# Counting edge units one chunk at a time, and naming, loading and summing earlier at the tiles that are summed by kind, in a relational graph network on one core

**Profile.** One profiled execution on the slowest core, in us unless ns is written; L12 is line 12 of the kernel. 1 busy time (PEld: TensorE's weight loads), 2 busy tenths in 40 slices (PEclk: granted clock), 3 DMA queues, 4 the chain that ended last, 5 costly groups with the idle time before them and its releaser, 6 DMA issues.

```text
span 5850.5 us, 96950 instructions
## 1 busy us (share of the span) xinstructions
PE 4986.4 (85%) x16394; PEld 2957.2 (51%) x16395; DVE 2248.1 (38%) x5169; ACT 506.8 (9%) x1506; POOL 3911.8 (67%) x4072
## 2 busy tenths in 40 slices
PE   7999888888899999867899999988767778988665
PEld 4555544444455555444555555555444444555444
DVE  5121355555565565522333333344322222233333
ACT  2222100000000000000000000000000011111111
POOL 1554577766567776477777566577677776776776
PEclk9999989999899999988999999999988898999877
DMA  5554444444455555445666677555555565666443
GB/s 184 175 174 163 132 133 142 161 157 151 142 179 180 175 187 169 163 145 161 180 191 206 183 216 207 173 163 173 150 145 153 162 189 162 203 204 180 117 122 106
DMA packets 619556, 974.13 MB, mean 167 GB/s; under 512 B 198081, under 2 KB 443469, under 8 KB 619469
## 3 DMA queue, kind: packets, MB, share of 16 engines
q0 software_dynamic: 195072, 532.94, 31.5%
q10 hardware_dynamic: 410612, 428.87, 22.0%
q1 hardware_dynamic: 13785, 11.32, 0.6%
HBM read 728.76 MB, written 244.03 MB: 166 GB/s over the span
## 4 chain that ended last, share of the span: by engine, by line
PE 48%; POOL 22%; issue 15%; DMA 5%; DVE 4%; DVEq 3%; ACTq 2%; ACT 1%; POOLq 0%; SPq 0%
POOL gath L484 22%; PE bank L1183 21%; PE bank L1123 13%; PE bank L1282 8%; DMA gath<-ytab,rowslot 4%; PE bank L1251 3%; PE bank L1116 2%; DVE key_hot L986 1%; PE bank L1263 1%; DMA gath<-in_x,rowslot 1%; DVEq L984 1%; DVEq L343 1%; DVEq L374 1%; DVE low_hot L984 0%; PE bank L1102 0%
## 5 line engine op out<-in xcount | busy, mean ns | idle before, releaser
L484 POOL DMA_INDIRECT gath<-ytab,rowslot x3744 | 3603.1, 962 | 1547.7 <-issue 1095.5
L1183 PE MATMUL bank<-gath,hot 128*128 x9328 | 2573.5, 425 | 596.8 <-SPq L462 504.9
L1183 PEld LDWEIGHTS bank<-gath,hot 128*128 128x128 f32 x9328 | 1854.7, 209 | 1288.2 <-issue 1024.2
L875 DVE SCALAR_TENSOR_TENSOR hot<-node_no,base,dst_t 128x256 f32<-128x256 f32 x2142 | 1022.2, 486 | 1798.5 <-PE bank L1183 1754.9
L1123 PE MATMUL bank<-w_sb,h_t 128*128 128x512 f32 x2352 | 1037.0, 594 | 0.0
L1282 PE MATMUL bank<-dense 128*128 128x512 f32 x1568 | 705.0, 604 | 37.8 <-DMA dense<-htab 37.8
L1123 PEld LDWEIGHTS bank<-w_sb,h_t 128*128 128x128 f32 x2352 | 448.7, 191 | 502.4 <-issue 490.9
L484 POOL DMA_INDIRECT gath<-in_x,rowslot x320 | 305.8, 956 | 368.1 <-ACT rowslot L553 280.6
L572 ACT COPY rowslot<-rows_t x936 | 181.1, 193 | 4278.5 <-PE bank L1183 3764.9
L1282 PEld LDWEIGHTS bank<-dense 128*128 128x128 f32 x1568 | 297.5, 193 | 400.1 <-issue 355.2
L1251 PE MATMUL bank<-key_hot,low_hot 128*128 x1136 | 283.0, 342 | 141.6 <-DVE key_hot L986 124.2
(11 more groups left out here) (206 smaller groups left out, 1040.8 us busy)
## 6 DMA issues: line engine op xcount, KB each, us to landing
ytab<-ystage ACTq DMA_DIRECT2D x294, 512.0 KB
gath<-ytab,rowslot POOLq DMA_INDIRECT x3744, 2.8
dense<-atab ACTq DMA_DIRECT2D x56, 1024.0 KB
atab<-dense ACTq DMA_DIRECT2D x64, 784.0 KB
dense<-atab ACTq DMA_DIRECT2D x56, 768.0 KB
dense<-htab ACTq DMA_DIRECT2D x56, 512.0 KB
dense<-htab ACTq DMA_DIRECT2D x56, 384.0 KB
rtab<-rstage ACTq DMA_DIRECT2D x147, 128.0 KB
```

What stands on the lines that cost most here:

```text
L484: pool.indirect_dma_start(out=gath[:, i, :], out_offset=None, in_=table, in_offset=bass.IndirectOffsetOnAxis(ap=rowslot[:, i:i + 1], axis= ...
L875: V.scalar_tensor_tensor(hot[:, 2 * j:2 * j + 2, :], node_no[:, :].unsqueeze(1).broadcast_to([P, 2, P]), base[:, ds(row, 1)], given[:, col ...
L1183: made = mm(acc[:, 0:D], lhsT=hot[:, i, :], rhs=gath_flat[:, ds(of[i], D)], start=False, stop=False)
```

**Timings so far.**

| what | value |
|---|---|
| median of three runs | 5857.45 us (5847.72 to 5860.13) |
| time of the profiled execution, and its span | 5852.6 us, 5850.5 us |
| TensorE matmul, busy | 4986.4 us, 85% of the span |
| GpSimd, busy | 3911.8 us, 67% |
| VectorE, busy | 2248.1 us, 38% |
| ScalarE, busy | 506.8 us, 9% |
| granted TensorE clock, mean | 0.932 of full speed |
| layer 0 with the counts of edges | about 700 to 2450 us of the span |
| layers 1 and 2 | about 2450 to 4150 and 4150 to 5850 us |

**Computes.**

```python
def _rgcn_layer(x, W, root, bias, src, dst, seg):      # seg = edge_type * N_NODES + dst
    agg = segment_sum(x[src], seg, num_segments=8 * 6250)
    agg = agg.reshape(8, 6250, -1)
    return einsum('rnd,rde->ne', agg, W) + x @ root + bias

h = x
for l in range(2):
    h = relu(_rgcn_layer(h, W[l], root[l], bias[l], ...))
h = sigmoid(_rgcn_layer(h, W[2], root[2], bias[2], ...))
out = layernorm(x + h)
```

**Modification.** Four things are changed. The counting of a unit goes chunk by chunk: the plan holds the first chunk and the exact number of chunks (at least two) and no longer pairs; TensorE's first matmul of a unit opens the bank itself, so that the matmuls with zeros that opened its two banks (392 columns each) go, and those that close them have 2 columns in place of 392. VectorE builds the one-hots of the next unit's first chunk ahead of the quads that lie between two units. The matmuls with zeros that open and close a tile's sum have 2 columns in place of 256. At the tiles that are summed by kind, ScalarE starts the load of the next block of nodes there, and in the tile after it names four quads in place of one before it turns to its transfers; VectorE finishes the sum of the tile before and only then takes the group.

```diff
...
 BPLAN = 2
-PACK = 10
+PACK = 11
+AHEAD = 4
 XNODES = 16
+SPARE = 2
 XWINDOWS = KT * P // XNODES
...
     TILE = [tiles(l) for l in range(L)]
+
+    def after_tile(l, s):
+        return l > 0 and isinstance(s, int) and s > 0 and TILE[l][s - 1] < KT
+
+    AFTER = sorted({TILE[l][s] for l in range(1, L) for s in range(T) if after_tile(l, s)})
...
-            word = eng.value_load(bplan[0:1, ds(u * BPLAN, 1)], min_val=1, max_val=CP << PACK)
-            return eng.snap((word >> PACK) << 1), eng.snap(word & ((1 << PACK) - 1))
+            word = eng.value_load(bplan[0:1, ds(u * BPLAN, 1)], min_val=2, max_val=CP << PACK)
+            return eng.snap(word >> PACK), eng.snap(word & ((1 << PACK) - 1))
...
-            def name_rows(l, t, after_one):
+            def name_rows(l, t, after_one, ahead=1):
...
-                quad(new)
-                new = act.snap(new + 2)
+                for _ in range(ahead):
+                    quad(new)
+                    new = act.snap(new + 2)
                 after_one()
...
             def item(l, s, t, kind, g, s0):
+                late = after_tile(l, s)
+
                 def after_one():
+                    if late and l == L - 1:
+                        last_steps(s - 1, TILE[l][s - 1])
                     if isinstance(s, int) and s == 0:
...
                         flush(s - 2, None)
-                    if kind == "dense":
+                    if kind == "dense" and not late:
                         load_block(l, g, s, s0, 0)
+                    if kind == "tile" and l and 2 * g + 2 < GROUPS:
+                        load_block(l, 2 * g + 2, s + 1, s + 1, 0)
...
                 else:
-                    name_rows(l, t, after_one)
+                    name_rows(l, t, after_one, AHEAD if late else 1)
                 if kind == "dense":
                     load_block(l, g, s, s0, 1)
-                if l == L - 1:
+                if l == L - 1 and kind != "tile":
                     last_steps(s, t)
...
             link(V.tensor_scalar(xv["least"][:, :], part_no[:, :], 0.0, float(XPARTS[-1]), ALU.mult, ALU.add))
-            V.tensor_scalar(v["least"][:, :], v["some"][:, :], 2.0, None, ALU.add)
+            link(V.tensor_scalar(v["least"][:, :], v["some"][:, :], 2.0, None, ALU.add))
+            for t in AFTER:
+                link(V.tensor_scalar(v["some"][:, :], part_no[:, :], float(t), float(AHEAD + 1), ALU.is_equal, ALU.mult))
+                link(V.tensor_tensor(v["least"][:, :], v["least"][:, :], v["some"][:, :], ALU.max))
             for w in range(XWINDOWS - 1):
...
             ends(near, near_lo, uv, uv["far"][:, :])
-            V.tensor_copy(ui["i0"][:, :], uv["first"][:, :])
-            link(V.tensor_copy(ui["i1"][:, :], uv["last"][:, :]))
-            V.tensor_scalar(ui["i2"][:, :], ui["i0"][:, :], 1, None, ALU.arith_shift_right)
-            link(V.tensor_scalar(ui["i3"][:, :], ui["i1"][:, :], 1, None, ALU.arith_shift_right))
-            V.tensor_copy(uv["hi"][:, :], ui["i3"][:, :])
-            link(V.tensor_copy(uv["lo"][:, :], ui["i2"][:, :]))
-            link(V.tensor_tensor(uv["many"][:, :], uv["hi"][:, :], uv["lo"][:, :], ALU.subtract))
-            link(V.tensor_scalar(counts[:, 4:5], uv["many"][:, :], 1.0, None, ALU.add))
+            link(V.tensor_tensor(uv["many"][:, :], uv["last"][:, :], uv["first"][:, :], ALU.subtract))
+            link(V.tensor_scalar(counts[:, 4:5], uv["many"][:, :], 1.0, 1.0, ALU.max, ALU.add))
...
             dve.wait_ge(sum_ready, 2)
-            V.scalar_tensor_tensor(bplan_c[:, 0:1], uv["lo"][:, :], float(1 << PACK), counts[:, 4:5], ALU.mult, ALU.add)
+            V.scalar_tensor_tensor(bplan_c[:, 0:1], uv["first"][:, :], float(1 << PACK), counts[:, 4:5], ALU.mult, ALU.add)
             V.tensor_tensor(bplan_c[:, 1:2], acc[:, 6:7], counts[:, 4:5], ALU.subtract)
...
                     builders[0][0]()
+                    builders[0][1]()
                 after_first()
                 for i in range(parts):
-                    if builders and i:
-                        builders[i][0]()
+                    if builders:
+                        if i:
+                            builders[i][1]()
+                        if i + 1 < parts:
+                            builders[i + 1][0]()
                     with dve.Fori(cut(dve, second, end, i, parts), cut(dve, second, end, i + 1, parts), 2) as g:
...
                     if builders:
-                        builders[i][1]()
+                        builders[i][2]()
...
-                def hots(k):
+                def chunk_hots(u, turn, c):
+                    slot = dve.snap(turn & (HOTS - 1))
+                    dve.wait_ge(hot_free, turn + 1)
+                    V.tensor_scalar(flat(low_hot[:, ds(slot, 1), :]), iota_16[:, 0:P],
+                                    low_t[:, column(c, 1)], None, ALU.is_equal)
+                    V.tensor_scalar(flat(key_hot[:, ds(slot, 1), :]), iota_16[:, :], unit_key[:, ds(u, 1)],
+                                    key_t[:, column(c, 1)], ALU.add, ALU.is_equal).then_inc(hots_ready, 1)
+
+                def first_hots(k):
                     u, chunk, many, past = units[k]
-                    with dve.Fori(0, many) as i:
-                        turn = dve.snap((past + i) * 2)
-                        c = dve.snap(chunk + i * 2)
-                        for j in range(2):
-                            at = dve.snap(c + j)
-                            slot = dve.snap((turn & (HOTS - 2)) + j)
-                            dve.wait_ge(hot_free, turn + (j + 1))
-                            V.tensor_scalar(flat(low_hot[:, ds(slot, 1), :]), iota_16[:, 0:P],
-                                            low_t[:, column(at, 1)], None, ALU.is_equal)
-                            V.tensor_scalar(flat(key_hot[:, ds(slot, 1), :]), iota_16[:, :], unit_key[:, ds(u, 1)],
-                                            key_t[:, column(at, 1)], ALU.add, ALU.is_equal).then_inc(pair_ready, 1)
+                    chunk_hots(u, past, chunk)
+
+                def other_hots(k):
+                    u, chunk, many, past = units[k]
+                    with dve.Fori(1, many) as i:
+                        chunk_hots(u, dve.snap(past + i), dve.snap(chunk + i))
...
-                return [(lambda k=k: hots(k), lambda k=k: keep(k)) for k in range(stages * BATCH)]
-
-            def take_group(l, kind, g):
-                if kind != "dense":
-                    return
+                return [(lambda k=k: first_hots(k), lambda k=k: other_hots(k), lambda k=k: keep(k))
+                        for k in range(stages * BATCH)]
+
+            def take_even_group(l, kind, g):
+                if kind == "dense" and g % 2 == 0:
+                    take_group(l, g)
+
+            def take_group(l, g):
                 dve.wait_ge(group_ready, (l - 1) * GROUPS + g + 1)
...
                     before()
+                    if l:
+                        take_group(l, 2 * g + 1)
                     after_first()
...
                     before()
+                    take_group(l, 2 * g + 1)
                     last_steps(s)
...
             for l in range(L - 1):
-                walk(dve, l, item, take_group)
+                walk(dve, l, item, take_even_group)
                 next_h(l, T - 1)
...
                 dve.wait_ge(y_stored[half], 16 * T * L)
-            walk(dve, L - 1, last_item, take_group)
+            walk(dve, L - 1, last_item, take_even_group)
             last_sum(T)
...
+            def open_sum():
+                mm(acc[:, D:D + SPARE], lhsT=nought[0:1, 0:P], rhs=nought[0:1, 0:SPARE], start=True, stop=False)
+
+            def close_sum():
+                return mm(acc[:, 0:SPARE], lhsT=nought[0:1, 0:P], rhs=nought[0:1, 0:SPARE], start=False, stop=True)
+
             def quad(g, before, step):
...
                             turn(w - 1)
-                        mm(acc[:, 0:D], lhsT=nought[0:1, 0:P], rhs=nought[0:1, 0:D], start=True, stop=False)
+                        open_sum()
                     with pe.Fori(cut(pe, first, end, i, XPARTS[w]), cut(pe, first, end, i + 1, XPARTS[w]), 2) as g:
                         quad(g, 2, step)
-                mm(acc[:, 0:D], lhsT=nought[0:1, 0:P], rhs=nought[0:1, 0:D], start=False, stop=True).then_inc(xsum_ready, 1)
+                close_sum().then_inc(xsum_ready, 1)
             turn(XWINDOWS - 1)
...
                         quad(g, before, step)
-                mm(acc[:, 0:D], lhsT=nought[0:1, 0:P], rhs=nought[0:1, 0:D], start=False, stop=True).then_inc(acc_ready, 1)
+                close_sum().then_inc(acc_ready, 1)
...
-                    def pair(i):
-                        turn = pe.snap((past + i) * 2)
-                        for j in range(2):
-                            slot = pe.snap((turn & (HOTS - 2)) + j)
-                            pe.wait_ge(pair_ready, turn + (j + 1))
-                            for d in range(PAIR):
```

(27 more changed lines are left out.)

**Outcome.** Faster: a run takes 3.0% less time than it did.

The changed kernel takes 5678.11 us (median of four runs, 5666.87 to 5679.22) against 5852.59 us for the kernel before in the same comparison: a ratio of 0.9697, 95% interval 0.9678 to 0.9715. That is 174 us faster, inside the forecast range, and 45 us more than the forecast sum.

The account below looks back on a forecast made before the run. GpSimd's gathers were taken as the floor in every layer, leaving only its waits to win. Gains of 85 us in layer 0, 35 at summed tiles and 10 from narrow opens and closes, together 130, gave 5728 us, between 5655 and 5800.

Parts of the forecast that it names:

- forecast range: Whole kernel: a time between 5655 and 5800 us, with 5728 us predicted; faster with 0.93, same 0.04, slower 0.03.
- forecast sum: Whole kernel: 85 us in layer 0, 35 at second summed tiles, 10 from narrow opens and closes, together 130 us.
- GpSimd's waits are what faster counting can win: Layer 0: GpSimd's gathers set a floor, 1559 of 1750 us; only its 168 us of waits for named rows can go.
- About 128 visits go: Layer 0: of 568 chunk visits about 440 stay; the rest save some 95 us on the TensorE and VectorE lockstep.
- The opening and closing matmuls bring 35 us: Layer 0 units: these matmuls lose about 110 of 132 us, but VectorE's one-hots take much of it, leaving 35 us.
- such loops: Counting of units: loops of one chunk could cost VectorE more than the visits saved; part of the 5890 us case.
- the way to a slower time: Unit boundaries: early one-hots delay the quads' own, TensorE waiting 0.77 us at 81 boundaries; with one-chunk loops, 5890 us; slower 0.03.
- The deduction for GpSimd's floor: Layer 0: where four units share a tile GpSimd is already close to its floor, so 130 us is cut to 85.
- Summed tiles, 35 us: Layers 1 and 2: sixteen gathers named ahead win about 35 of 43 us at second summed tiles; first ones nothing if GpSimd lags.
- 10 us for narrow opens and closes: Tiles' sums: narrower opening and closing matmuls bring perhaps 10 us more.
- the 130 us ahead of the deduction: Layer 0: some 95 us of visits and 35 us of opening and closing matmuls, before the cut to 85 us.

**Why the prediction was right in its direction and range, and where its sum was wrong.**

The main cause of the gain: counting the edges in exact chunks takes 126 of 568 visits off the lockstep of VectorE and TensorE in layer 0. That lockstep had kept TensorE from freeing slots, and so ScalarE from naming rows for GpSimd. With the units rounded out to whole pairs again, and all else changed, the kernel took 5807.86 us against 5678.11 us: 132 us by the ratios, three quarters of the whole gain, and GpSimd's waits for named rows in layer 0 were 175.1 us in place of 35.5.

**GpSimd's waits are what faster counting can win: right.** The prediction read 168 us of waits for named rows in layer 0 as all that there was to win. They fell to 35.5 us, and layer 1 began 127 us earlier. With all of the change but the counting the waits were 155.8 us and layer 1 began 14 us earlier, so the counting itself won 120 us of waits and 113 us of time there.

**About 128 visits go: right, but their price was too low.** The trace after shows 442 visits for the estimated 440 (a unit was rounded out at both of its ends, on average by one chunk in all). The prediction priced a visit at 0.68 us of TensorE, twice the mean of 342 ns, and at the 0.77 us of its two one-hots, some 95 us for 128 visits. The 0.68 us is a wrong reading: the two matmuls overlap, and the 568 visits kept TensorE busy for 283.0 us, 0.50 us each. Put back, the 126 visits cost 132 us, 1.05 us each: their matmuls are busy for 71 us more, 0.56 us each, and the waits before them grew from 110 to 170 us, 0.48 us each. In a loop of one chunk a turn is not just its longest instruction.

**The opening and closing matmuls bring 35 us: wrong, they bring next to nothing.** Put back alone, they cost 5 us, inside the interval, though they are 131 us of busy time, and layer 0 lasts 14 us longer with them. TensorE had waits that they fill: with them its idle time before the quads and the visits of layer 0 fell from 220 to 140 us.

**A price that the sum did not have: the loop.** Whole pairs, matmuls with zeros of 392 columns and late one-hots in a loop of one chunk took 5844.4 us; the same in the old loop over pairs, beside the rest of the change, 5789.07 us. With the first visit of each unit outside its loop, the new form has 440 turns at 568 visits where the pairs had 284, and that form costs 49 us by the ratios. The prediction named such loops only as a danger, on VectorE. VectorE was as busy with them as without (1004 and 1000 us in layer 0); TensorE was busy for 61 us more, at a lower granted clock. So the exact count has to earn the price of its own loop first.

**Early one-hots were named as the way to a slower time: they work the other way.** They were to hold back the quads' one-hots by 0.77 us at 81 boundaries between units, 62 us; the rest of the way to the 5890 us named there, the loops on VectorE, had no price from a row. Without the early one-hots the kernel took 5703.26 us, 25 us longer by the medians and 35 us by the ratios: they are worth more at the start of a unit than they cost, and the sum had nothing for them.

**The deduction for GpSimd's floor was the step that failed.** From 130 us the prediction took away 45 and kept 85 for layer 0, since GpSimd was taken to be close to its floor where four units share a tile. The trace before shows otherwise. Up to 1580 us, with TensorE still at those tiles, GpSimd waits 86.6 us for named rows, half of the 168 us of the layer. In the kernel after it waits 14.0 us up to the same place, which it reaches at 1510 us, 70 us earlier. The rest of the layer went from 83.1 to 21.5 us of such waits.

**Summed tiles, 35 us, and 10 us for narrow opens and closes: the size was low, and half of the places were missed.** The whole change without the counting took 5789.07 us, 53 us under the kernel before by the ratio. In its trace 14 us were gained up to layer 1's first gather, where only the narrow opens and closes can act, then 20 us in layer 1 and 36 us in layer 2; as profiled it was 69 us shorter than the kernel before. The prediction looked for gaps only at the second summed tiles, and gave the first ones nothing if GpSimd was behind there. It was not: the trace before has gaps of 25.1 and 21.3 us there as well. And not all gaps were to be had. At layer 1's second summed tile GpSimd still waits 14.1 of 23.1 us: 7.7 us behind ScalarE, which stands 21.1 us at its transfers until the products are emptied, and 6.1 us for slots that TensorE frees later. The changed kernel gained 23 us in layer 1 of its two gaps' 48 us, and 37 us of 41 in layer 2, which has no products. With one quad named ahead in place of four the kernel was 37 us slower. The remaining 16 us of the 53 are within what such differences are good to; the last steps that now come behind the names, the earlier load, VectorE's order and the narrow matmuls were not told apart by runs. For the last steps the trace with one quad named ahead shows each of layer 2's two gaps 7 us shorter than in the kernel before.

So one term that was too high (zeros), one price that was missing (the loop), terms that were too low or absent (visits, first summed tiles, early one-hots) and a needless deduction left the forecast 45 us short of the measured 174. That the 130 us ahead of the deduction come near the 124 us that the counting is worth is luck: they were to be 95 us of visits and 35 us of zeros, and the runs have 132 us of visits, 5 of zeros and 35 of early one-hots, less 49 for the loop.

**What to carry to other kernels.**

When one engine feeds slots and three others free them, read its waits for what a faster loop can win; then price the loop by a turn (both engines' busy time and the waits between them), not by its longest instruction or by the mean durations of instructions that overlap, and look for matmuls that only fill a wait before counting them as gain. A unit of work that is rounded up to a convenient pair pays for the rounding on every engine of the lockstep. Before giving a place no gain, look for its waits in the trace: here the first summed tiles had gaps as long as the second ones. And compare two traces at the same piece of work, not at the same time.

**What the runs showed of the hardware.**

Which form a loop has showed in TensorE's clock. With 568 visits, one chunk per turn, layer 0 had a granted clock of 0.92; with the same visits in turns of two, 0.96. The mean of a gather's matmul was 432 ns against 415, that of a visit 360 against 340, and TensorE's instructions in layer 0 sum to 61 us more. Of the clock's two levels, 1.2 and 2.4 GHz, the lower one was thus granted for longer. Before the visits, up to 2400 us, TensorE stood still for 49 us in place of 8 with nothing to wait for that the profile shows, but for 88 us in place of 129 for one-hots, so that in all it stood about as long, 149 and 146 us. What lowered the clock is thus not shown. The Trainium skill, page "TensorE: Matmul & The Clock Gate", section "What's actually happening", says that the throttled state is the default one and that activity releases it; these two traces, in which TensorE was idle for 186 of 1774 us and for 185 of 1712 us, neither bear that out nor speak against it.

The branch of a turn is short by the Trainium skill, page "Advanced Engine Details and Errata", section "Control Flow Timing": about 108 ns for a compare-and-branch. No run here shows a branch by itself. An estimate by that page for 156 more turns is 17 us, a third of the 49 us measured; so the branch alone does not explain the price of the loop here.

A matmul of 2 columns, one that closes a unit, was not 196 times shorter than one of 392: 163 ns against 349. Two of them in a row kept TensorE busy for 0.19 us, which is hardly more than one, and two of 392 columns for 0.54 us on average.
